# A gated attention and expert kernel: q and k stacked through DRAM, in a pipeline of seven steps

### Which function is being tuned?

```python
x = x + tanh(g_xattn) * attention(layernorm(x), ctx, ctx)   # q from x, k and v from ctx, each with weights and bias
#   score = q @ k.T / sqrt(16);  softmax over the keys;  @ v
x = x + tanh(g_ffn) * experts(layernorm(x))                 # router, top 2 of 8
#   silu(x @ gate) * (x @ up) @ down, 512 hidden values, weighted by a softmax of the two
```

### What was edited?

The projections give q and k with the values of a head on partitions and the tokens in the free dimension. ScalarE takes the first bf16 part from PSUM with the bias, VectorE the rest, ScalarE the second part and GpSimd the third. Each of the three parts is written once to DRAM, and read back with repeats by twelve transfers per element (three per tensor and half of the heads), so that the parts land as 96 rows for each head. The 64 transposes, their evictions and the repeats in SBUF go. The maxima are transposed to partitions 96 to 111, from which ScalarE copies them, repeated over four heads, to sixteen rows under q; under k stand sixteen rows that are -1 where a row belongs to the head and 0 elsewhere. ctx is loaded twice, for k and for v. The second normalisation moves from VectorE to ScalarE. The pipeline reaches from five steps ahead (loads) to three behind, where it reached from two ahead to two behind, with four steps ahead of the first element where there were two, and three behind the last where there were two.

```diff
+        stacked = [[nc.dram_tensor(f"split_{'qk'[t]}{k}", [SPLIT * HD, H * S], BF16, kind="Internal").ap()
+                    for t in range(2)] for k in range(2)]
...
-            for c in range(-2, FIRST):
+            for c in range(-4, FIRST):
                 one(Step(0, c))
...
-            for c in range(LAST + 1, B + 2):
+            for c in range(LAST + 1, B + 3):
                 one(Step(0, c))
...
-                for m in range(MROWS):
-                    sp.dma_start(q_st[k][KROWS + m:KROWS + m + 1, HALF * half:HALF * (half + 1), :],
-                                 max_t[half][m * HALF:(m + 1) * HALF, :]).then_inc(max_in[k], 16)
+            def spread_out(el, t):
...
+                sp.wait_ge(part3, el.count(2, 2 - t))
+                sp.dma_start(stacked[k][t].rearrange("(r d) (h s) -> (d h) r s", r=SPLIT, h=H // CHUNK), parts[:, t, :, :]
+                             ).then_inc(split_out[t][k], 16)
+            def stacked_in(el, half):
...
+                if half == 0:
+                    for t in range(2):
+                        sp.wait_ge(split_out[t][k], el.landed())
+                if el.after_first(H, HALF * (half + 1) - 2 * H):
+                    sp.wait_ge(st_ps, el.count(H, HALF * (half + 1) - 2 * H))
+                heads = slice(HALF * half, HALF * (half + 1))
+                for t, to in enumerate((q_st, k_st)):
+                    source = stacked[k][t].rearrange("r (h s) -> r h s", h=H)
+                    for first, n in ((0, 3), (3, 2), (5, 1)):
+                        skip = (SPLIT - n) * t
+                        sp.dma_start(to[k][first * HD:(first + n) * HD, heads, :],
+                                     source[skip * HD:(skip + n) * HD, heads, :]).then_inc(qk_in[half][k], 16)
...
+                if nxt.live():
+                    stacked_in(nxt, 1)
+                if ahead.live() and ahead.c >= 2:
+                    load_x(ahead)
+                if lead.live() and lead.c >= 1:
+                    load_ctx_k(lead)
...
+                if prep.live():
+                    spread_out(prep, 1)
+                if near.live():
+                    stacked_in(near, 0)
+                if near.live() and near.c >= 1:
+                    load_ctx_v(near)
+                if prep.live():
+                    spread_out(prep, 0)
...
+                    nc.gpsimd.tensor_tensor(parts[:, j, 2 - 2 * j, :], rest[j], parts[:, j, 1, :], ALU.subtract
+                                            ).then_inc(part3, 1)
...
+            for t in range(2):
+                for dt in range(DT):
+                    for c in range(CHUNK):
+                        nc.scalar.copy(
+                            w_qk[t][:, dt, c, :].rearrange("p (d h) -> p d h", d=HD),
+                            w_raw[t][:, dt, :].rearrange("p (h c d) -> p c d h", c=CHUNK, d=HD)[:, c, :, :]
+                        ).then_inc(qk_w_ready, 1)
...
+                    for c in range(CHUNK):
+                        nc.scalar.activation(parts[:, j, 2 * j, c * S:(c + 1) * S], (bank_a, bank_b)[j][:, c * S:(c + 1) * S],
+                                             ACT.Identity, bias=bqk[:, j, c:c + 1]).then_inc(part1, 1)
...
+                    nc.scalar.copy(parts[:, j, 1, :], rest[j]).then_inc(part2, 1)
...
-                    nc.scalar.copy(max_t[half][:, :], bank_c[:, :].bitcast(BF16)[0:MROWS * HALF, 0:S]
+                    nc.scalar.copy(q_st[el.turn()][KROWS:KROWS + MAXROWS, 4 * n:4 * (n + 1), :],
+                                   bank_c[KROWS:KROWS + MAXROWS, 0:S].unsqueeze(1).to_broadcast([MAXROWS, 4, S])
                                    ).then_inc(max_t_sb, 1)
...
-                    nc.vector.tensor_copy(p[:, 0, :, 1:3, :], p[:, 0, :, 0:1, :].to_broadcast([P, H, 2, HD]))
-                    nc.vector.tensor_copy(p[:, 1, :, 3:6:2, :], p[:, 1, :, 0:1, :].to_broadcast([P, H, 2, HD])
-                                          ).then_inc(parts_ready, 1)
...
-                    nc.vector.tensor_copy(
-                        q_st[nxt.turn()][0:KROWS, h0:h0 + 8, j * P:(j + 1) * P],
-                        bank_a[:, :].bitcast(BF16)[0:KROWS, :].rearrange("p (h s) -> p h s", h=8)
-                    ).then_inc(stack_a_sb, 1)
+                    for c in range(CHUNK):
+                        nc.vector.scalar_tensor_tensor(
+                            out=rest[j][:, c * S:(c + 1) * S], in0=(bank_a, bank_b)[j][:, c * S:(c + 1) * S],
+                            scalar=bqk[:, j, c:c + 1], in1=parts[:, j, 2 * j, c * S:(c + 1) * S],
+                            op0=ALU.add, op1=ALU.subtract).then_inc(rest_ready, 1)
...
-                    for h in range(8):
-                        i = nc.tensor.transpose(to[:, :].bitcast(BF16)[0:KROWS, h * P:(h + 1) * P],
-                                                parts[j][:, t, h0 + h, :, :].rearrange("p r d -> p (r d)"),
-                                                ident_b[:, :])
-                    i.then_inc((stack_a_ps, stack_b_ps)[t], 1)
+                def project_heads(t, c, of, to):
+                    for dt in range(DT):
+                        i = nc.tensor.matmul(to[:, c * S:(c + 1) * S], w_qk[t][:, dt, c, :], of[:, dt, :],
+                                             start=dt == 0, stop=dt == DT - 1)
...
-                        i = nc.tensor.transpose(
-                            to[:, :].bitcast(BF16)[0:MROWS * HALF, j * P:(j + 1) * P],
-                            max_parts[half][:, j, :, :].rearrange("p m h -> p (m h)"), ident_b[:, :])
+                        i = nc.tensor.matmul(bank_c[KROWS:KROWS + MAXROWS, j * P:(j + 1) * P],
+                                             max_parts[half][:, j, :, :].rearrange("p m h -> p (m h)"), ident_b[:, :],
+                                             start=True, stop=True, tile_position=(0, KROWS))
...
-                                                 k_st[k][0:KROWS + MROWS, h, kt * P:(kt + 1) * P],
-                                                 q_st[k][0:KROWS + MROWS, h, :], start=True, stop=True)
+                                                 k_st[k][0:KROWS + MAXROWS, h, kt * P:(kt + 1) * P],
+                                                 q_st[k][0:KROWS + MAXROWS, h, :], start=True, stop=True)
```

More of the change, by code:

```diff
@@ L43 @@
 QT = S // P
-PARTS = 6
-KROWS = PARTS * HD
+SLOTS = 6
+SPLIT = 3
+KROWS = SLOTS * HD
+CHUNK = 2
 MROWS = 2
+MAXROWS = MROWS * H // 2
 STRIP = 32
@@ L128, in program @@
         max_parts = [sb(f"max_parts{k}", [P, QT, MROWS, HALF], BF16) for k in range(2)]
-        max_t = [sb(f"max_t{k}", [MROWS * HALF, S], BF16) for k in range(2)]
+        minus_own = sb("minus_own", [P, HALF], BF16)
         stats = sb("stats", [P, QT, 6])
@@ L364, in load, with load_ctx_k @@
+            def load_ctx_k(el):
+                if el.after_first(QT, 0):
+                    sp.wait_ge(proj_ps, el.count(QT, 0))
                     sp.sem_inc(sp_went_on, 1)
[L365 to L373, removed]
+                sp.dma_start(ctx_k, ctx_t[:, el.rows()].rearrange("(t p) s -> p t s", p=P)).then_inc(ctx_k_in, 16)
@@ L397, in one @@
-            def one(step):
-                prep, nxt, post = step.to(2), step.to(1), step.to(-1)
-                if prep.live() and step.c >= 0:
-                    load(prep)
+                if el.second():
+                    for half in range(2):
+                        sp.wait_ge(qk_in[half][k], el.to(-2).landed(96))
+                    sp.sem_inc(sp_went_on, 1)
+                sp.wait_ge(part3, el.count(2, 2 - t))
+                sp.sem_inc(sp_went_on, 1)
+                sp.dma_start(stacked[k][t].rearrange("(r d) (h s) -> (d h) r s", r=SPLIT, h=H // CHUNK), parts[:, t, :, :]
+                             ).then_inc(split_out[t][k], 16)
@@ new lines, in one @@
+                    if prep.live() and h == 6:
+                        second_part(1)
+                    if late.live() and h in (6, 7):
+                        if h == 6:
+                            act.wait_ge(rstd2_ready, late.count(1, 1))
+                            if late.second():
+                                act.wait_ge(xn_out[late.turn()], late.to(-2).landed())
+                                act.wait_ge(xn_t_ps, late.count(1, -1))
+                        norm_apply(h - 6, rstd2, shift2, x1[late.turn()], xn[late.turn()], xn_ready)
@@ L1002, in one @@
-                    if nxt.live():
-                        for v in S_UNITS[h]:
-                            heads_maxima(nxt, v)
+                    if route.live() and h == 0:
+                        top_logit()
+                    if lead.live() and h == 4:
+                        norm_moments(lead, stats, mv, norm_step)
+                    if nxt.live() and h == 8:
+                        split_maxima(nxt, 0)
+                    if post.live() and h in (10, 11):
+                        head_sums(h - 10)
@@ new lines, in one @@
+                    if prep.live() and h == 6:
```

(49 more changed lines are left out.)

568 lines of the change are left out of this document (236 added, 332 removed).

### What does the profiler show before the change?

How to read it: one execution, slowest core, us unless ns; L and a number is a source line. 1 busy time by engine, 2 the same in 40 slices (tenths; PEclk the granted TensorE clock), 3 DMA queues, 4 the chain that set the end, 5 groups by cost and what they waited for, 6 DMA issues and landing times.

```text
span 912.6 us, 20511 instructions
## 1 busy us (share of the span) xinstructions
PE 796.4 (87%) x5830; PEld 613.4 (67%) x5831; DVE 540.6 (59%) x1575; ACT 435.2 (48%) x800; POOL 389.7 (43%) x421
## 2 busy tenths in 40 slices
PE   3799998988989999999863089999999999999995
PEld 2567666666666766666532078888888888888884
DVE  5677887988999988989779422223232223232231
ACT  2476765767766767767582032222232322232321
POOL 3222243444443444444236424454454444454552
PEclk9899999999999999999975589999999999999998
DMA  4014245011111011111106013233233223233332
GB/s 167 22 61 135 76 129 151 26 48 48 58 58 58 24 58 36 57 58 35 37 24 207 7 33 56 47 53 52 46 49 54 47 47 57 46 50 54 46 52 30
DMA packets 59355, 54.86 MB, mean 60 GB/s; under 512 B 17232, under 2 KB 52816, under 8 KB 59312
## 3 DMA queue, kind: packets, MB, share of 16 engines
q1 hardware_dynamic: 43344, 35.62, 12.8%
q0 software_dynamic: 15680, 18.69, 12.6%
q10 hardware_dynamic: 288, 0.00, 0.0%
HBM read 35.73 MB, written 18.29 MB: 59 GB/s over the span
## 4 chain that ended last, share of the span: by engine, by line
PE 56%; DVE 17%; issue 14%; POOL 5%; DMA 4%; ACT 3%; DVEq 1%; POOLq 0%; SPq 0%; ACTq 0%
PE bank L1389 22%; PE bank L1399 13%; DVE maxes L974 4%; PE bank L1207 4%; PE bank L1185 3%; PE bank L1408 3%; PE bank L1192 3%; PE bank L1222 2%; PE bank L1251 2%; POOL expert_rows L563 2%; DMA work<-max_t 2%; PE bank L1375 2%; DVE work L1046 2%; POOL work L529 1%; ACT work L647 1%
## 5 line engine op out<-in xcount | busy, mean ns | idle before, releaser
L587 POOL DMA_INDIRECT out_rows<-y_sb,row_info x71 | 112.4, 1583 | 182.5 <-DVE y_sb L1143 177.2
L690 ACT ACTIVATE work<-bank 128x512 f32<-128x512 f32 x256 | 149.8, 594 | 78.9 <-PE bank L1251 74.8
L974 DVE TENSOR_REDUCE maxes<-bank 128x2 f32<-128x512 f32 x256 | 171.7, 682 | 23.7 <-PE bank L1222 21.0
L1136 DVE TENSOR_TENSOR hid<-silu,bank 128x512 f32<-128x512 f32 x71 | 48.8, 688 | 202.6 <-PE bank L1389 202.6
L1399 PE MATMUL bank<-w_dn,hid_t 128*128 x568 | 134.4, 380 | 0.8 <-ACT hid_t L757 0.8
L1389 PE MATMUL bank<-hi,rows_hi 128*128 x284 | 118.8, 418 | 6.1 <-issue 5.1
L1222 PE MATMUL bank<-work 96*128 96x256 bf16 x512 | 100.2, 278 | 17.7 <-DVE maxes L974 15.9
L1389 PE MATMUL bank<-hi,rows_lo 128*128 x284 | 112.7, 397 | 0.0
L1251 PE MATMUL bank<-work 98*128 98x256 bf16 x512 | 102.3, 283 | 11.2 <-DMA work<-max_t 7.3
L1389 PE MATMUL bank<-w_lo,rows_hi 128*128 x284 | 111.3, 392 | 0.0
L1399 PEld LDWEIGHTS bank<-w_dn,hid_t 128*128 128x128 f32 x568 | 102.5, 190 | 11.9 <-issue 1.0
(11 more groups left out here) (143 smaller groups left out, 1231.2 us busy)
## 6 DMA issues: line engine op xcount, KB each, us to landing
work<-in_x SPq DMA_DIRECT2D x32, 256.0 KB, 2.9
work<-in_ctx_t SPq DMA_DIRECT2D x16, 256.0 KB, 3.0
w_gu<-in_w_gate SPq DMA_DIRECT2D x4, 1024.0 KB, 6.5
w_gu<-in_w_up SPq DMA_DIRECT2D x4, 1024.0 KB, 9.8
out_rows<-work SPq DMA_DIRECT2D x16, 256.0 KB, 2.2
normed_rows<-work SPq DMA_DIRECT2D x16, 256.0 KB, 2.2
w_dn<-in_w_down SPq DMA_DIRECT2D x4, 1024.0 KB, 9.5
row_info<-expert_rows SPq DMA_DIRECT2D x71, 1.0 KB, 1.7
```

The source lines that it names most:

```text
L587: nc.gpsimd.indirect_dma_start(out=out[:, :], out_offset=bass.IndirectOffsetOnAxis(ap=row_info[w][:, 0:1].bitcast(U32), axis=0), in_=y_sb[ ...
L690: nc.scalar.activation(probs[h % NPROB], st_bank[h % 2][:, :], ACT.Exp, scale=float(HD) ** -0.5).then_inc(exp_done, 1)
L974: nc.vector.tensor_reduce(maxes[:, v // 8, (v // 4) % 2, 2 * (v % 4):2 * (v % 4) + 2], s_bank[v % 2][:, :].rearrange("p (h s) -> p h s", h ...
```

### How fast was the old version?

| what | before |
|---|---|
| time, median of 3 runs | 923.06 us (920.75 to 927.96) |
| span of the profiled execution | 912.6 us |
| PE busy | 796.4 us (87%) |
| DVE busy | 540.6 us (59%) |
| ACT busy | 435.2 us (48%) |
| POOL busy | 389.7 us (43%) |
| moved by DMA | 54.86 MB, mean 60 GB/s |

### What happened to the run time?

Faster: a run takes 4.7% less time than it did.

The kernel after takes 878.48 us (median of 4 runs, 877.58 to 880.88) where before took 922.82 us (median of 4, 920.75 to 927.96): a ratio of 0.9532, with a 95% interval of 0.9491 to 0.9573. The profiled execution after has a span of 875.5 us, 37.1 us less than the 912.6 us before; the medians differ by 44.3 us, mainly since the profiled execution of before was a quick one.

The account below looks back on a forecast made before the run. The prediction took TensorE and VectorE together to bound the attention stage. From 923 us it took 72 for sixteen elements and added 12 for the ends, 863, then said 868 for ScalarE's lack of slack; range 836 to 908 us.

Parts of the forecast that it names:

- TensorE and VectorE bound it, at 25 us each, and would fall to about 20 and 19.5: Attention stage, per element: both engines together set the pace; losing transposes, evictions, second normalisation and repeats lightens them to these loads.
- A load of 20 us fills 88% of the period, so 22.5 us, and sixteen elements give 72 us: Attention stage: an element's period falls from 27.0 us by 4.5 us, over sixteen elements.
- out of slack and priced at 5 us: ScalarE in attention: no slack left between its exponentials, so the forecast was put at 868 us instead of 863.
- The ends cost 12 us: Two more steps before the first element, one behind the last, with a DRAM trip and weight reordering: about 12 us.
- The transfers have room: Attention DMA: about 2.6 MB more per element, 173 GB/s, fits, since 157 GB/s took a share of 0.49.
- the rival that they slow the kernel: Attention DMA: one queue delivers only 135 GB/s, scores wait, an element takes 29 us, kernel about 965; slower had 0.08.

### Why the prediction came out right, and by a reason that was half of it

**The main cause.** The gain comes from two things: the new order of the steps, and the work that left TensorE and VectorE. Of the 59.1 us that the stretch from the first to the last exponential lost, 27 came back when the work was put back into the new order, and 32 did not. Four kernels show it by the time of that stretch (granted TensorE clock from 150 to 390 us in brackets):

| | with the stacking's work | with most of it gone |
|---|---|---|
| old order | 433.0 us (0.99) | 418.5 us (0.93) |
| new order | 401.0 us (0.99) | 373.9 us (0.96) |

In the new order, with 64 transposes and eight VectorE operations per element added back and nobody waiting for them, the kernel took 908.2 us, 0.9874 of before. By busy time the added loads are only about four fifths of what had left, so the 32 us may be too much for the order: scaled by that, an estimate, some 34 us go with the work and 25 with the order. The clock, which rose from 0.96 to 0.99 with the loads, hides a further part of their price that is not known.

In the old order, the kernel with 8 transposes per element for 64 and evictions of an eighth of the width took 0.9985 of the time before (0.9947 to 1.0024): no gain clear of noise, with zeros written at the start that cost 7 us. This does not show that lighter engines are worth nothing there. VectorE lost 1.5 us per element of the 4.9 that it lost in the new kernel, since its repeats, its bias addition and its normalisation stayed. TensorE lost 1.2 us (24.8 to 23.6) where 4.4 were taken out: the eight transposes left stood alone and took 2.0 us where 64 in rows had taken 5.0, and its granted clock fell from 0.99 to 0.93. So the price of each part without the other stays open in the old order.

What in the old order held the step is shown in part. With the stacking's work thinned, the maxima on their way by DMA were 10.1% of the chain that ended last, for 2.4% in before; the kernel after has no such transfer. "The new order" is a bundle: the stacking that nobody waits for, the copy of the maxima straight from PSUM, the deeper pipeline and the places in the slots; no run undid one of these alone.

**TensorE and VectorE bound it, at 25 us each, and would fall to about 20 and 19.5.** The sizes are right: 20.8 and 19.5 us per element were measured, and ScalarE 19.3 for 19 forecast. That they bound it by their load was the step that failed: the prediction gave nothing to the order of the steps, and with most of the load back 32 of the 59 us stayed gained. VectorE can stand at 187 of 192 us when the order lets it: with eight operations per element added on it alone, it was busy 23.4 us and an element took 24.0. Before, with 24.4 us of VectorE and 24.8 of TensorE, it took 27.0. The busy shares of 90 and 92% looked like a bound, and were two loads in an order that left each of them about a tenth of the time idle. The Trainium skill, in "Perfetto Trace Analysis", section "Identifying the Most-Contended Engine", advises to optimise the engine with the highest occupancy first, and adds that for TensorE the busy share of the matmuls is no good measure of how close it is to its peak. The runs here agree with the advice in part: the work that left these two engines gave some 27 to 34 of the 59 us, and the rest came without it. How far TensorE stood from its peak, no run here shows.

**A load of 20 us fills 88% of the period, so 22.5 us, and sixteen elements give 72 us.** The term was too large: the stretch lost 59.1 us and came to 23.4 us per element. That it came so near is in part luck, since by the four kernels above only some 27 to 34 us of it go with the load. ScalarE, which the prediction saw as out of slack and priced at 5 us, holds more than that: with its four copies of the maxima per element cut from 1.005 to 0.365 us, the kernel took 857.2 us for 878.5, so these copies likely make up a good part of the miss.

**The ends cost 12 us.** They cost 22.8 us, 10.2 at the start and 12.6 behind the last exponential. This miss and that of the stretch point the same way, and the range held both. At the start the trip through DRAM is not the price of its transfers. The timeline of after shows the parts of the first element issued to DRAM at 21.30 and 23.33 us, and the first read back issued at 34.52 us, because in the queue's order it stands behind a load for the next element (31.43 us) and the next element's write, which waits for that element's parts until 34.03 us; the first scores start at 40.83 us:

```profile
21.30 0.37 SPq L407 DMA_DIRECT2D split_k<-work  x1
...
23.33 0.37 SPq L407 DMA_DIRECT2D split_q<-work  x1
...
31.43 0.37 SPq L368 DMA_DIRECT2D work<-in_ctx_t  x1
...
34.03 0.37 SPq L407 DMA_DIRECT2D split_k<-work  x1
34.52 1.50 SPq L425 DMA_DIRECT2D work<-split_q  x3
...
40.83 0.61 PE L1227 MATMUL bank<-work 96*128 96x256 bf16 x2 [3.67 <-DMA work<-split_k]
```

So 11 us pass between the write of the last part and the first read, where a write lands in 4 to 5 us (medians 3.8 and 4.9): about 6 us of the 10.2 are this place in the queue, an estimate. Behind the last exponential the pipeline runs one step longer than before; no run took a part of it out, so how the 12.6 us divide stays open.

**The transfers have room; the rival that they slow the kernel.** The bytes were right: 96.36 less 54.86 MB is 2.6 MB per element, and 176 GB/s were moved for 173 forecast. The rival, a queue that delivers only 135 GB/s, did not come about. The share of the DMA engines was not as read: 0.78 for "room" drawn from 0.49 at 157 GB/s. That the transfers slow nothing is not quite shown: with the data read back cut to an eighth the share fell to 0.55 and the kernel took 872.2 us, a ratio to before of 0.9473 (0.9421 to 0.9524) for 0.9532 (0.9491 to 0.9573), so they cost some 5 us or nothing.

### What carries over to other kernels?

Two engines at 90% do not prove that their work sets the pace: put work on one of them, or take work out with the data left wrong, and time it. Here one run each way told that the order of the steps held part of the time. Read busy time and granted clock of such a run as well: TensorE lost 1.2 us per element where 4.4 were taken out. A stretch read from one profiled execution needs the spread of the timed runs beside it. When an order is laid anew, look for the next engine that the saved time lands on (here the copies on ScalarE), and in the first steps for a transfer that stands in its queue behind a wait of the next element.

### What did the runs show of the hardware that was not expected?

TensorE's granted clock went with the load in these runs. From 150 to 390 us it was 0.99 before, 0.96 after, 0.99 again with 64 transposes per element put back, and 0.93 in the kernel before with its stacking thinned. In one step of that last kernel TensorE was busy 1.61 of the 3.3 us from 266.0 us on, and then had 0.57 and 0.50 of its clock for 3.5 us; 0.50 is the lower of its two levels (1.2 of 2.4 GHz). A pair of the same matmuls took 0.39 us before that and 0.63 in it (timeline of that kernel):

```profile
268.16 0.39 PE L1253 MATMUL bank<-work 98*128 98x256 bf16 x2
...
271.78 0.63 PE L1253 MATMUL bank<-work 98*128 98x256 bf16 x2
```

So part of what was taken from TensorE was lost again to its clock, and part of what was added was won back.

The share of the DMA engines depends on more than the rate: 157 GB/s stood at 0.49 before, and 176 GB/s at 0.78 after, 0.0031 and 0.0044 per GB/s. The read back to 48, 32 and 16 partitions is not alone to blame: with seven eighths of its bytes gone, though as many transfers, 122 GB/s still stood at 0.55, 0.0045 per GB/s. What else makes the transfers of the new kernel dearer stays open.

In the tail of the kernel after, small VectorE operations on two or four values per partition, elsewhere about 0.16 us, lasted more than 4 us when a GpSimd subtraction ran (timeline of after):

```profile
436.18 4.49 POOL L347 TENSOR_TENSOR w_lo<-w_gu,hi 128x2048 fp32r<-128x2048 f32 x1
436.36 4.34 DVE L974 CAST slots<-slot_f 128x4 uint32<-128x4 f32 x1
...
454.06 4.49 POOL L347 TENSOR_TENSOR w_lo<-w_gu,hi 128x2048 fp32r<-128x2048 f32 x1
454.11 4.47 DVE L982 TENSOR_SCALAR token_f<-token_f 128x2 f32<-128x2 f32 x1
```

Each ends within 0.05 us of the GpSimd operation beside it. The Trainium skill, in "SBUF — State Buffer", section "Who interferes with whom", says that VectorE's casts and its operations with a scalar can need the pair of SBUF ports that it shares with GpSimd, and that the one who starts first holds it for the whole instruction; the trace agrees, with 4.34 and 4.47 us beside 4.49. Both lie on the chain that ended last (4.34 and 4.39 us of it), but the kernel before has such holds in its tail too (3.92 us for one operation and 4.88 for two), so they do not explain why the tail grew.

A copy on ScalarE took 1.005 us for 16 partitions by 1,024 values, where the eviction of 96 partitions by 1,024 took 1.007 us before, and with 256 values on 16 partitions it took 0.365: the columns set its time, and repeating sixteen rows over four heads is as dear as a full eviction.
